# A pre-norm decoder block on eight cores: GpSimd turns V by the double angle and makes low halves of weights, under a new order of calls

## The chip, the cores and the metric

One Trainium2 chip, all 8 cores. The batch of 32 rows (128 tokens of width 512 each) is split, 4 rows a core; each core does the whole block for its rows and the cores exchange nothing. The metric is the device time of the slowest core in microseconds.

## The reference, cut to what matters

```python
def _L0_attn_ref(X, W_in, b_in, W_out, b_out, gamma, beta):   # X is already layer-normed
    Xn = _layernorm(X, gamma, beta)
    QKV = Xn @ W_in + b_in
    Q, K, V = jnp.split(QKV, 3, axis=-1)
    K = _rotary(K, ROT_DIM)          # first 256 of 512 columns are turned, by pairs
    V = _rotary(V, ROT_DIM)
    A = jnp.sum(_cos_sim(K) * _cos_sim(V), axis=-2)
    A = (1.0 - IDENTITY_WEIGHT) * A + IDENTITY_WEIGHT
    Y = A[:, None, :] * Q
    Y = Y @ W_out + b_out
    return Y + X
...
x = x + _L0_attn_ref(_layernorm(x), ...)
x = x + _L0_xattn_ref(_layernorm(x), ctx_512, ctx_512)   # 32 query heads, 8 key heads of 16
x = x + _L0_ffn_ref(_layernorm(x), ...)                  # 512 -> 2048 -> 512, gelu, 8 experts of rank 8, top 2
```

In the product of turned K and turned V, each pair of columns needs only the double angle: with (k1, k2) and (v1, v2) of a pair turned by the same angle, the two products of the pair are half the sum k1v1 + k2v2 plus or minus half of (k1v1 - k2v2) cos 2a - (k1v2 + k2v1) sin 2a.

## The kernel before

Everything that needs float32 precision is done by splitting: a scaled value is written as a float16 high half and a float16 low half, and three matmuls (high x high, high x low, low x high) stand for one. So each weight piece is loaded as float32 into a stage, ScalarE writes the scaled high half (`high_weights`, line 643) and VectorE the low half, value times scale minus high (`low_weights`, line 1013). There are 21 pieces: 0 to 3 keys and values of W_in, 4 to 7 its queries, 8 W_out, 9 the router and A1, 10 B2, 11 A2, 12 B1, 13 to 16 W1 (128 x 2048 each), 17 to 20 W2. Stages are reused, so SyncE's load of a later piece waits for the low half of the earlier one (`wait_split`).

The four batch rows of a core form two groups g of two rows b. For each group: statistics (`stats_x`), scales on GpSimd (`norm_scales`), the normed x (`norm_x`), turned by TensorE (`turn_xn`, line 1530), scaled by gamma and beta on ScalarE (`scale_xn`), split (`high_xn`, `low_xn`); projections `project_kv` (line 1567) and `project_q` (line 1585). Keys stay in PSUM; ScalarE copies V to SBUF (`keep_v`) and takes both norms (`kv_norms`). VectorE multiplies K by V and the swapped halves (`multiply_kv`), then by the tables of cos 2a and sin 2a (`fold_kv`, lines 1057 and 1058), which GpSimd makes from cos and sin in `double_angles`. GpSimd's `token_weights` makes the cosine-similarity weight of each token times a row of shares. `sum_tokens` (lines 1603 and 1605) sums over tokens with 6 + 2 float32 matmuls of 2 or 1 moving columns, each two records in the trace. Then `make_a`, `scale_q`, `split_qa`, `project_y` (line 1622) and `make_x1`. Cross attention follows: `make_query`, `turn_queries` (line 1650), `first_queries` and `second_queries` (the copies of its halves by VectorE and ScalarE), `scores_for_max` (line 1675), `take_max` (line 1102), `shifted_scores` (line 1695), `exps`, `weigh_values` (line 1711), `keep_values`, `turn_back`, `divide_values`, `add_attention`, `stats_x2`, `ffn_norm` on GpSimd, `make_h3` (line 1129). The network: `turn_h3`, `high_h3` and `low_h3`, `adapter_and_router`, 16 `hidden` chunks (line 1763), `first_hidden` and `second_hidden`, gelu on ScalarE, `low_weighted` on GpSimd (line 580), `second_down`, `sum_down`, `width_out` (line 1806), output. The network of group 0 runs with the cross attention of group 1 between its chunks.

Each engine takes its instructions in the order in which its program issues them, and that order is written out by hand, call by call, in a list for each of the five engines. A call waits only on semaphores, and whatever stands behind a waiting call on its engine waits too. `keep_warm(i, n)` issues n matmuls of the identity whose result nobody reads; 70 stand ahead of the first `turn_xn`, 27 behind the second.

## Time and profile before

| | us |
|---|---|
| median of 3 runs | 245.77 (244.28 to 247.76) |
| the profiled execution | 245.81 |
| its span on the slowest core (core 2) | 243.9 |
| spans of the eight cores | 237.9 to 243.9 |
| busy on core 2: TensorE, VectorE, ScalarE, GpSimd | 226.0, 169.7, 133.2, 52.2 |

The span is the time from the first to the last instruction of a core; the rest of the execution lies around it. The shares of busy time are averages over stages with different limits, so the stages are read one by one below. Engines in the rows: PE is TensorE, DVE VectorE, ACT ScalarE, POOL GpSimd, SP SyncE; "L643" is line 643 of the kernel.

### The profile page before, as it was taken

The page shows a single profiled execution, that of the slowest core. Times are in us where ns is not written, and L with a number is a line of the kernel's source. Part 1 is how long each engine was busy: PE and PEld are TensorE (multiplying, and loading weights), DVE is VectorE, ACT ScalarE, POOL GpSimd, SP SyncE. Part 2 cuts the span into 40 slices and gives each one's busy share as a digit, 9 for nine tenths or more (in the row PEclk, how much of TensorE's full clock was granted, in tenths as well). Part 3 has the DMA queues.
Part 4 walks back from the last instruction along what each step waited for, and adds up shares of the span by engine and source line. Part 5 has one row for each costly group of instructions (what it writes and reads, how often), then busy time and mean ns, then how long its engine had stood idle before and what let it go on. Part 6 is the DMA issues. An engine that isn't in the chain of part 4 may idle for free.

```text
span 243.9 us, 5131 instructions; the slowest of 8 cores (237.9 to 243.9 us)
## 1 busy us (share of the span) xinstructions
PE 226.0 (93%) x1961; PEld 153.6 (63%) x1961; DVE 169.7 (70%) x388; ACT 133.2 (55%) x278; POOL 52.2 (21%) x95
## 2 busy tenths in 40 slices
PE   6789999999998787499999999999999999999994
PEld 6634674566765432368889895444557868867651
DVE  3677757679765999676898889677796546445253
ACT  2395895259416876062988777743012765555320
POOL 6508910211000010200323324311100222222230
PEclk9999999999857999959999999999999999999999
DMA  6997004990089100540810000000002000000002
GB/s 144 280 320 209 0 7 106 186 251 0 3 192 315 55 0 0 194 154 0 276 70 4 0 3 3 1 0 3 0 3 86 0 3 1 3 0 4 0 0 86
DMA packets 10703, 18.06 MB, mean 74 GB/s; under 512 B 4020, under 2 KB 5044, under 8 KB 10040
## 3 DMA queue, kind: packets, MB, share of 16 engines
q1 hardware_dynamic: 10680, 17.75, 26.0%
q8 instruction: 15, 0.25, 0.4%
q14 instruction: 8, 0.07, 0.1%
HBM read 16.70 MB, written 1.05 MB: 73 GB/s over the span
## 4 chain that ended last, share of the span: by engine, by line
PE 74%; DVE 15%; POOL 3%; DMA 2%; ACT 2%; issue 2%; DVEq 0%; ACTq 0%; POOLq 0%
PE bank L1763 18%; PE bank L1806 16%; PE bank L1585 4%; PE bank L1783 3%; PE bank L1567 3%; PE bank L1650 3%; PE bank L1695 3%; DVE Qp L1102 3%; PE bank L1768 3%; PE bank L1769 3%; PE bank L1711 3%; DVE w L1013 3%; PE bank L1603 3%; DVE stat L1018 2%; DMA X<-in_x 2%; PE bank L1675 2%
## 5 line engine op out<-in xcount | busy, mean ns | idle before, releaser
L1763 PE MATMUL bank<-xnT_then_h3T,w 128*128 128x256 f16 x384 | 49.0, 282 | 0.0
L1806 PE MATMUL bank<-w_in_and_w_out_then_w,hs 128*128 128x512 f16 x192 | 45.8, 379 | 0.0
L580 POOL TENSOR_TENSOR ffn_scratch<-ffn_scratch 128x256 f16<-128x256 f32 x32 | 25.4, 805 | 88.0 <-ACT ffn_scratch L756 88.0
L1763 PEld LDWEIGHTS bank<-xnT_then_h3T,w 128*128 128x128 f16 x384 | 38.2, 101 | 5.8
L749 ACT ACTIVATE OUT<-bank,cols 128x256 f32<-128x256 f32 x64 | 28.6, 469 | 23.0 <-PE bank L1769 17.8
L1806 PEld LDWEIGHTS bank<-w_in_and_w_out_then_w,hs 128*128 128x128 f16 x192 | 18.0, 98 | 18.4 <-issue 1.6
L1205 DVE TENSOR_TENSOR ffn_scratch<-OUT,rhoB 128x256 f32<-128x256 f32 x32 | 14.7, 458 | 20.8 <-ACT OUT L749 13.2
L1102 DVE TENSOR_REDUCE Qp<-bank 128x4 f32<-128x512 f32 x32 | 20.0, 684 | 0.3 <-PE bank L1675 0.3
L1219 DVE TENSOR_TENSOR hs<-ffn_scratch,hs 128x256 f16<-128x256 f32 x32 | 13.9, 433 | 8.0 <-ACT hs L760 7.8
L1013 DVE SCALAR_TENSOR_TENSOR w_in_and_w_out_then_w<-region_b,w_in_and_w_out_then_w 128x1024 f16<-128x1024 f32 (+2 forms) x13 | 16.4, 1281 | 1.4 <-ACT w_in_and_w_out_then_w L643 1.3
L1768 PE MATMUL bank<-zT,lb1h 128*128 128x256 f16 x64 | 16.3, 273 | 0.0
L1769 PE MATMUL bank<-zT,lb1l 128*128 128x256 f16 x64 | 16.3, 273 | 0.0
L517 POOL TENSOR_TENSOR nrm<-mv,small 128x1 f32<-128x1 f32 x8 | 1.5, 189 | 65.2 <-DVE mv L1020 65.2
L1215 DVE SCALAR_TENSOR_TENSOR ffn_scratch<-OUT,ffn_scratch 128x256 f32<-128x256 f32 x32 | 14.2, 445 | 1.4
L756 ACT ACTIVATE ffn_scratch<-ffn_scratch 128x256 f16<-128x256 f32 x32 | 12.2, 410 | 4.7 <-PE bank L1784 4.2
L760 ACT ACTIVATE hs<-ffn_scratch 128x256 f16<-128x256 f32 x32 | 12.9, 412 | 3.4 <-DVE ffn_scratch L1215 3.4
L643 ACT ACTIVATE w_in_and_w_out_then_w<-region_b 128x2048 f16<-128x2048 f32 (+2 forms) x9 | 12.8, 1435 | 0.9 <-DMA region_b<-in_w2t 0.6
L1567 PE MATMUL bank<-w_in_and_w_out_then_w,xnT_then_h3T 128*128 128x512 f16 x48 | 11.0, 380 | 1.1 <-DVE xnT_then_h3T L1034 1.1
L1524 PE MATMUL bank<-idb 128*128 128x128 f16 x113 | 9.4, 263 | 2.0 <-POOL idb L510 2.0
L1567 PE MATMUL bank<-w_in_and_w_out_then_w,region_b 128*128 128x512 f16 x48 | 10.9, 379 | 0.0
L1018 DVE BATCH_NORM_STATS2 stat<-X 128x6 f32<-128x512 f32 x12 | 8.2, 687 | 3.5 <-DMA X<-in_x 3.4
L1650 PE MATMUL bank<-idf,Qp 128*128 128x128 f32 x64 | 9.4, 295 | 1.3 <-DVE Qp L1102 0.9
(227 smaller groups left out, 446.5 us busy)
## 6 DMA issues: line engine op xcount, KB each, us to landing
region_b<-in_w2t SPq DMA_DIRECT2D x4, 1024.0 KB, 7.7
hs<-in_w1t SPq DMA_DIRECT2D x3, 1024.0 KB, 6.7
X<-in_x SPq DMA_DIRECT2D x2, 512.0 KB, 8.5
hs<-in_w_in SPq DMA_DIRECT2D x2, 512.0 KB, 7.3
region_b<-in_w_in SPq DMA_DIRECT2D x2, 512.0 KB, 11.2
region_b<-in_w_out SPq DMA_DIRECT2D x2, 512.0 KB, 13.5
region_b<-in_b1t SPq DMA_DIRECT2D x2, 512.0 KB, 7.2
region_b<-in_w1t SPq DMA_DIRECT2D x1, 1024.0 KB, 9.8
```

The costliest lines, as they stand in the source:

```text
L580: pool.tensor_tensor(t2s[:, s, 1, :], T2[:, s, :], t2s[:, s, 0, :], ALU.subtract).then_inc(t2_lo.sem, 1)
L749: act.activation(out[:, c % 2, :], HB[g][c][:, 0:T], ACT.Gelu_apprx_tanh, bias=b1c[:, c:c + 1], scale=1.0 / (SX * SW)).then_inc(done.sem, 1)
L1013: low = dve.scalar_tensor_tensor(as_made(i, lo[:, cs]), by_pair(i, staged(i, rows)[:, cs]), scale, as_made(i, hi[0:rows, cs]), ALU.mult, A ...
L1102: dve.tensor_reduce(Qp[:, b, :, u, DH:DH + 1], AB[1 + u % 4][:, :].rearrange("p (h t) -> p h t", h=HPG), AX.X, ALU.max, negate=True).then_ ...
L1205: dve.tensor_tensor(T2[:, s, :], H2[:, s, :], rhoB[:, :], ALU.mult).then_inc(t2_rdy.sem, 1)
L1215: dve.scalar_tensor_tensor(HS[:, s, :], H1[:, s, :], SH, T2[:, s, :], ALU.mult, ALU.add).then_inc(hs_rdy.sem, 1)
L1567: mm(out[h][:, :], xnT[g][:, xp, k, bs], w_in[:, wp, k, (1 + h) * D:(2 + h) * D], start=(k == 0 and xp == 0 and wp == 0), stop=False, skip ...
L1650: last = pe.transpose(AB[1 + half][:, h * P:(h + 1) * P], Qp[:, b, h, 4 * half:4 * half + 4, :].rearrange("p u e -> p (u e)"), idf[:, :])
L1763: mm(HB[g][c][:, 0:T], w1[:, wp, k, cs], h3T[:, xp, k, :], start=(k == 0 and (xp, wp) == PASSES[0]), stop=False, skip_group_check=True)
L1768: mm(HB[g][c][:, 0:T], lb1h[:, cs], zT[:, k, :], start=False, stop=False, skip_group_check=True)
L1769: return mm(HB[g][c][:, 0:T], lb1l[:, cs], zT[:, k, :], start=False, stop=True, skip_group_check=True)
L1806: mm(bank[:, :], hs[:, xp, c, b * S:(b + 1) * S], w2[:, wp, c, :], start=(c == 0 and (xp, wp) == PASSES[0]), stop=False, skip_group_check= ...
```

## The change

1. `turn_v` (new, GpSimd): the kept V is multiplied by the tables and added up, V cos 2a + swapped V (-+ sin 2a), into `turned_v`. `double_angles` doubles its sine table for it and is called earlier. `multiply_kv` waits for it and multiplies K by V and K by the turned V; `fold_kv` is gone. `sum_tokens` has 4 + 2 matmuls instead of 6 + 2, the shares 7 columns instead of 11.
2. Pieces 13 to 16: ScalarE first scales the stage in place (`scale_weights`, float32 to float32), then writes the high half from it; GpSimd makes the low half by a plain subtraction in four quarters of 128x512 (`low_split`); VectorE no longer does.
3. The lists of calls of all five engines are in another order, and the number of `keep_warm` calls differs.

```diff
+        turned_v = routing[:, 0:GB * ROT].rearrange("p (b n) -> p b n", b=GB)
...
+        POOL_PIECES = [W_OUT + 5, W_OUT + 6, W_OUT + 7, W_OUT + 8]
...
         def wait_split(eng, n):
-
-            eng.wait_ge(s_lo, n)
+            by_pool = sum(i < n for i in POOL_PIECES)
+            if n > by_pool:
+                eng.wait_ge(s_lo, n - by_pool)
+            if by_pool:
+                eng.wait_ge(s_lo_p, by_pool)
...
+            load_rope()
+            load_columns()
             load_x(0)
             load_piece(0)
-            load_columns()
             load_piece(1)
...
-                pool.tensor_tensor(sin, ffn_scratch[:, 0:ROT], ffn_scratch[:, ROT:2 * ROT], ALU.subtract).then_inc(s_tables, 1)
+                tab.step(pool.tensor_tensor(sin, ffn_scratch[:, 0:ROT], ffn_scratch[:, ROT:2 * ROT], ALU.subtract))
+                tab.link(pool.tensor_tensor(cos, cos, cos, ALU.add))
+
+            def turn_v(g, b):
+
+                pool.wait_ge(v_kept.sem, v_kept.count(g, b + 1))
+                v, by_cos = KV[g][:, b, 1, 0:ROT], turned_v[:, b, :]
+                by_sin = KV[g][:, b, 0, 0:ROT]
+                if g:
+
+                    pool.wait_ge(kv_used.sem, kv_used.count(0, b + 1))
+                tab.step(pool.tensor_tensor(by_cos, v, sin, ALU.mult))
+                for o in range(2):
+                    tab.step(pool.tensor_tensor(by_sin[:, o::2], v[:, 1 - o::2], cos[:, o::2], ALU.mult))
+                tab.wait()
+                pool.tensor_tensor(by_cos, by_cos, by_sin, ALU.add).then_inc(v_turned.sem, 1)
...
+            def low_split(i, part, parts):
+                rows, n = pieces[i][3].shape[0], pieces[i][1][-1] // parts
+                cs = slice(part * n, (part + 1) * n)
+                pool.wait_ge(s_hi, i + 1)
+                low = pool.tensor_tensor(pieces[i][3][:, cs], staged(i)[:, cs], pieces[i][2][:, cs], ALU.subtract)
+                if part == parts - 1:
+                    low.then_inc(s_lo_p, 1)
...
             keys_ones()
+            value_padding()
+            double_angles()
+            norm_scales(0)
             query_padding()
-            norm_scales(0)
             norm_scales(1)
-            double_angles()
+            turn_v(0, 0)
+            turn_v(0, 1)
             token_weights(0, 0)
...
+            def scale_weights(i):
+                act.wait_ge(s_stage[slot_of[i]], stage_count(i))
+                act.activation(staged(i), staged(i), ACT.Copy, scale=pieces[i][4]).then_inc(s_scaled, 1)
+
             def high_weights(i):
+                if i in POOL_PIECES:
+                    act.wait_ge(s_scaled, POOL_PIECES.index(i) + 1)
+                    act.activation(pieces[i][2], staged(i), ACT.Copy).then_inc(s_hi, 1)
+                    return
...
                 dve.wait_ge(norms.sem, norms.count(g, 2 * (b + 1)))
+                dve.wait_ge(v_turned.sem, v_turned.count(g, b + 1))
                 k, v = KV_B[g][b][0], KV[g][:, b, 1, :]
                 l1.link(dve.tensor_tensor(KV[g][:, b, 0, :], k[:, :], v[:, :], ALU.mult))
-                for o in range(2):
-                    last = dve.tensor_tensor(v[:, o:ROT:2], k[:, 1 - o:ROT:2], v[:, o:ROT:2], ALU.mult)
-                last.then_inc(kv_used.sem, 1)
...
+                dve.tensor_tensor(v[:, 0:ROT], k[:, 0:ROT], turned_v[:, b, :], ALU.mult).then_inc(kv_used.sem, 1)
...
-                even_odd = [(prod[:, 0, 0:ROT], 1, 1), (prod[:, 1, ROT:2 * ROT], 3, 5), (prod[:, 1, 0:ROT], 7, 9)]
+                even_odd = [(prod[:, 0, 0:ROT], 1, 1), (prod[:, 1, 0:ROT], 3, 5)]
```

The new order of calls, where the prediction speaks of it:

- SyncE: rope, columns, x(0), piece 0, 1, 2, x(1), 3, the key and value biases, 7, 4, 5, 6, 8, the query bias, 9, the output bias, keys, 10, values, 12, 11, 13, rows, 14 and on as before.
- GpSimd: after `token_weights(0, 1)` come `turn_v(1, 0)`, `query_norm(0, 0)`, `token_weights(1, 0)`, `turn_v(1, 1)`, `low_split` 13 quarter 0, `token_weights(1, 1)`, 13 quarter 1, `query_norm(0, 1)`, 13 quarters 2 and 3, then 14 (1, 3), 15 (3), 14 (0), 15 (1, 2, 0), `ffn_norm(0, 0)`, 16 (2, 3, 0, 1), `ffn_norm(0, 1)`, both `query_norm` of group 1, `low_weighted` of chunks 0 to 2, 14 (2), and the rest.
- ScalarE, from `second_queries(0, 0, 0)`: `kv_norms(1, 0)`, high 10, `make_base(0, 1)`, `make_base(1, 0)`, high 11, high 12, `make_base(1, 1)`, `keep_v(1, 1)`, scale 13, high 13, `kv_norms(1, 1)`, `second_queries(0, 0, 1)`, `exps` 0 to 3, `scale_q(1, 0)`, `exps` 4 to 7, `scale_q(1, 1)`, `keep_values(0, 0)`, `second_queries(0, 1, 0)`, scale 14, scale 15, high 14, high 15, scale 16, `second_queries(0, 1, 1)`, `keep_values(0, 1)`, `exps` of row 1, 0 to 3, high 16, and so on.
- VectorE: `multiply_kv(0, 1)` stands right behind `multiply_kv(0, 0)`, ahead of `low_xn(1, 0)`; the low halves of 13 to 16 are gone.
- TensorE: `turn_xn(0, 0)`, 20 warming matmuls, `turn_xn(0, 1)`, 10 more, then `project_kv`; `shifted_scores(0, 0, 0)` stands ahead of `sum_tokens(1, 0)` and `shifted_scores(0, 0, 1)` ahead of `sum_tokens(1, 1)`; four `hidden` chunks stand ahead of `turn_routing(0)` instead of three; one `keep_warm(2, 8)` instead of two. From there on the calls of all engines are the same ones in another order.

## Rows read from the trace of the kernel before

**Rows 1.** The view of the cores: span and mean granted clock.
```profile
core 0: 238.5 us, clock 0.983
core 2: 243.9 us, clock 0.963
```

**Rows 2.** Windows, core 2: stretch; length, PE, PEld, DVE, ACT, POOL busy; clock, DMA.
```profile
22.00:66.00 44.00, 43.33 (x332) 28.44 (x331) 31.98 (x66) 27.71 (x54) 12.35 (x26) 1.00 0.40 81
66.00:76.00 10.00, 10.00 (x48) 6.62 (x46) 5.42 (x4) 3.78 (x8) 0.00 (x0) 0.51 0.81 172
76.00:102.00 26.00, 19.02 (x182) 9.50 (x180) 23.49 (x44) 15.57 (x25) 1.46 (x4) 1.00 0.23 87
102.00:112.00 10.00, 8.52 (x57) 6.70 (x58) 5.96 (x26) 4.84 (x9) 0.73 (x2) 0.66 0.42 158
112.00:240.00 128.00, 127.63 (x1209) 90.11 (x1207) 88.60 (x209) 68.47 (x162) 27.52 (x38) 1.00 0.06 22
```

**Rows 3.** The chain that ended last, core 2: start us, us, engine, tile, line.
```profile
88.41 6.61 DVE w L1013 x3
...
101.37 0.56 DVE XN L1129
```

**Rows 4.** Timelines: core 2 (two rows), then core 0; start, us, engine, line.
```profile
60.75 1.09 PE L1650 MATMUL bank<-idf,Qp 128*128 128x128 f32 x8
...
76.73 1.18 PE L1675 MATMUL bank<-kT,ffn_scratch 16*128 16x128 f32 x32 [0.29 <-issue]
...
59.96 1.09 PE L1650 MATMUL bank<-idf,Qp 128*128 128x128 f32 x8
...
71.67 1.17 PE L1675 MATMUL bank<-kT,ffn_scratch 16*128 16x128 f32 x32 [0.37 <-ACT ffn_scratch L705]
...
96.24 0.55 DVE L1129 TENSOR_SCALAR XN<-X,mv,nrm 128x512 f32<-128x512 f32 x1 [0.81 <-POOL nrm L518]
```

**Rows 5.** Timeline of SyncE's queue on core 2, the start.
```profile
0.74 0.43 SPq L424 DMA_DIRECT2D X<-in_x  x1
...
1.73 0.42 SPq L421 DMA_DIRECT2D cols<-in_cols  x1
...
8.16 0.61 SPq L443 DMA_DIRECT2D rope<-in_rope  x1
```

**Rows 6.** Timeline of GpSimd on core 2.
```profile
2.02 0.95 POOL L538 MEMSET kT<- 128x1024 f32 x1
...
8.32 0.19 POOL L528 TENSOR_TENSOR nrm<-mv,small 128x2 f32<-128x2 f32 x1 [3.61 <-DVE mv L1020]
...
26.38 1.05 POOL L553 TENSOR_TENSOR rope<-rope 128x256 f32<-128x256 f32 x1
27.51 0.73 POOL L554 TENSOR_TENSOR rope<-ffn_scratch 128x256 f32<-128x256 f32 x1
...
29.41 0.94 POOL L544 MEMSET vx<- 128x1024 f32 x1
```

**Rows 7.** Windows of line 1524 alone, core 2: length, PE and PEld busy (records), clock.
```profile
3.00:3.50 0.50, 0.50 (x8) 0.50 (x6) 1.00 1.00 295
...
8.00:8.50 0.50, 0.50 (x13) 0.50 (x10) 1.00 0.99 312
```

**Rows 8.** Timeline of TensorE on core 2, a token sum's first part.
```profile
61.87 1.57 PE L1603 MATMUL bank<-wv,region_b 128*128 128x2 f32 x12
```

**Rows 9.** Timeline of ScalarE on core 2.
```profile
76.53 1.50 ACT L693 ACTIVATE region_b<-bank,bqa,acol 128x128 f32<-128x128 f32 x4
...
80.83 1.93 ACT L643 ACTIVATE w<-hs 128x2048 f16<-128x2048 f32 x1
```

**Rows 10.** Line 580 (ns: min/median/max), then timelines of GpSimd and VectorE, core 2.
```profile
L580 POOL TENSOR_TENSOR ffn_scratch<-ffn_scratch x32: 666/670/3388, 117.2 to 233.7; 128x256 f16<-128x256 f32 x32
...
149.41 4.02 POOL L580 TENSOR_TENSOR ffn_scratch<-ffn_scratch 128x256 f16<-128x256 f32 x2 [5.62 <-ACT ffn_scratch L756]
...
149.91 2.35 DVE L1013 SCALAR_TENSOR_TENSOR w_in_and_w_out_then_w<-region_b,w_in_and_w_out_then_w 128x1024 f16<-128x1024 f32 x2
```

More of the change, by code:

```diff
@@ L807, in _ @@
             exps(0, 0, 3)
+            scale_q(1, 0)
             exps(0, 0, 4)
@@ L1335, in _ @@
             make_x1(1, 0)
-            make_x1(1, 1)
             low_h3(0, 0)
@@ L1397, in _ @@
             weigh_hidden(0, 10)
+            weigh_hidden(0, 11)
             low_sum(0, 8)
```

670 lines of the change are left out of this document (332 added, 338 removed).

## The prediction

> **What bounds the kernel now.** First the spans by core: core 2 sets the time with 243.9 us at a granted clock of 0.963; core 0, with the same instructions, needs 238.5 us at 0.983 [rows 1]. The profiled execution took 245.81 us, 1.9 us more than its span, and lies 0.04 us from the median (245.77), so I reckon on core 2's trace and add 1.9 us.
>
> Then the windows of core 2 [rows 2]. From 112 us TensorE is busy 127.63 of 128 us: that half is matmul work, and another order of it can give back 0.4 us at most. From 22 to 66 us it is busy 43.33 of 44 us. Slack is in two places. From 76 to 102 us TensorE is busy 19.02 of 26 us while VectorE is busy 23.49: here VectorE decides. And in two stretches the granted clock is at the lower level (1.2 GHz instead of 2.4): 0.51 over 66 to 76 us, 0.66 over 102 to 112 us.
>
> Last the chain [rows 3]: it begins with the load of x, its statistics, GpSimd's scales and the turned x; from 88.41 us three low halves of first-layer weights on VectorE (6.61 us, the pieces 14 to 16), and from 101.37 us the normed h3 on which the network waits.
>
> **What the clock costs.** The same step, the second batch row's scores for the maximum, starts on core 2 at 76.73 us and on core 0 (clock 1.00 there) at 71.67; the turned queries before, at 60.75 and 59.96 us, are only 0.8 us apart [rows 4]. So the low clock of 66 to 75 us costs core 2 5.06 - 0.79 = 4.3 us. That is most of a 2% effect (4.9 us, about what a measurement of this kernel tells from no change), and my forecast must say whether it stays.
>
> **The change part by part.**
>
> Start. SyncE now issues the rotary table and the columns ahead of x: 0.61 + 0.42 us plus gaps, so x is issued 1.1 us later [rows 5]. GpSimd makes the value padding (0.94 us) and the double angles ahead of the first scales [rows 6]. It is free after the keys' memset near 3.0 us, after the padding near 4.1; five operations of 1.05, 1.05, 1.05, 0.73 and, for the new doubling, 0.73 to 1.05 us end at 9.0 to 9.8 us, if the table lands by 4.8. Statistics of x would be ready at 8.32 + 1.1 = 9.4. Both are near; the scales slip by 1.1 us, at most 1.5. On cores whose x landed earlier the GpSimd term is 3 us, but those are not the slowest. Next, the 70 warming matmuls ahead of the turned x go. They ran at 8 per half microsecond until 7.5 us and at 13 after [rows 7], though the granted clock reads 1.00 throughout. In the new order this slow stretch starts with the turns themselves: the first four transposes take 1.1 instead of 0.67 us (their pace in the ratio 13 to 8), +0.4, and the first projection may begin slow, 0 to 1.2 us, I take 0.4. Start: +1.9 us. The wait for it is TensorE's, with everything queued behind.
>
> Turning V. GpSimd's turn takes 1.05 + 2 x 0.6 + 0.73 to 1.05 us, some 3.1 us a batch row [rows 6] (the halves estimated as half a 1.05 us multiply plus 0.1); VectorE loses the two folds and one of the two half multiplies, 0.8 us each time. Two turns and the first token weights finish near 34.8 us, by when TensorE, through the four query projections, arrives at 34.1: +0.7 us, and VectorE's second multiply, the low x and the first token sum's columns all queue behind the second turn. Against this each token sum has 8 of 12 records: 1.57 us becomes about 1.1 [rows 8], -0.44 us each. The sum of group 1 is also moved behind the first shifted scores. Walking the queues on, I find that scores at the same 63.9 us as now: the +1.9 us is absorbed by that move (2.0 us of matmul work no longer ahead of it), the shorter sums (-0.9 by then) and the +1.0 us of waits. Bounds of this step: -0.9 us (no waits) to +2 us (make_x1 now waits for make_base, which ScalarE issues behind another weight piece).
>
> 66 to 76 us. The second token sum of group 1 is shorter by 0.9 us at half clock. But ScalarE now issues scale_q(1,0) and scale_q(1,1) (1.5 us each [rows 9]) and a key-value copy ahead of second_queries(0,1,0): +1.5 us on the scores of the second row. VectorE's low half of piece 13 (2.3 us) ends no chain here.
>
> 76 to 102 us. VectorE loses 6.6 us on the chain [rows 3] and all of the fold work. What is late next is ScalarE: between the two second_queries it used to run 2 scalings of 1.93 us [rows 9] and now runs five passes, 9.3 us with their overlap, beside 8.4 us of scores, maxima and turns. From 73.9 it is through at 82.9, against 82.4 for the scores, so ScalarE decides by 0.5 us. Behind it stand the exponentials, high_weights(16) and then GpSimd's queue. GpSimd's quarter is the 128x512 form of the 128x256 subtract, which takes 0.67 us alone [rows 10]; with a fixed part of 0.19 us (the 2-element operation of [rows 6]) that is 1.15 to 1.34 us. Eleven quarters stand between the end of high_weights(14), near 79.3 us on a core at full clock, and ffn_norm(0,1), and two norms of 0.75 us: 79.3 + 11 x 1.25 + 0.75 = 93.8, ready before the statistics (96.1). VectorE operations that meet a quarter wait up to one quarter; I count two on the chain, 1.2 us, in that 96.1. h3 of the second row then starts at 97.0 us on a core at full clock. Core 0's comes at 96.24 [rows 4], which with core 2's 0.8 us is 97.04. So in the same clock state this whole front comes out even: VectorE's relief is spent on ScalarE, GpSimd and the wait for each other. Taken apart on core 2: +1.5 (ScalarE), -1.5 (the rest of the relief), -0.9 (token sum).
>
> 102 us on. The four hidden chunks stand ahead of the routing turn instead of three; the routing is ready 5.3 us after the router, four chunks take 5.24: even. After 112 us the order is new on all engines; TensorE has nothing to gain beyond 0.4 us; piece 14's last quarter (1.25 us) sits in GpSimd's pauses of 2 to 5 us. I take +0.3, bounds -0.4 and +3.
>
> **Sum** on core 2: +1.9 - 1.9 + 1.5 - 1.5 - 0.9 + 0.3 = -0.6 us: 245.2 us, with the clock falling as it does now. With the single steps at their ends (start 0.7 to 2.7 us, the second step -0.9 to +2, the last -0.4 to +3), not all at once, this case alone spans 242.5 to 249.
>
> **A rule against the change.** A GpSimd subtract of 256 columns that takes 0.67 us alone took most of 4.02 us (two of them) while VectorE ran two low halves of 1.2 us back to back beside it, both with two inputs in SBUF [rows 10]. The Trainium skill (SBUF — State Buffer, section "SBUF: two separate sides") states this as a rule: VectorE and GpSimd share a port pair that one holds for a whole instruction while the other waits, for VectorE operations with two SBUF inputs or in a two-port mode; by that rule the trace agrees. It is the mechanism of the second rival.
>
> **The rivals.**
> *The clock stays up (faster).* What ran before the fall near 65 us was a token sum with 2-column matmuls [rows 8]; there are a third fewer now, and the shifted scores separate them. If the slowest core then keeps 2.4 GHz through 66 to 76 us, the 4.3 us come back: 245.2 - 4.3 = 240.9. For it: cores 0 and 1 already do so. Against: TensorE still idles 1.5 us near 72, and all eight cores must escape. If moreover ScalarE's half microsecond is not binding and more of the 6.6 us comes through, 239. Chance 0.24 in all.
> *GpSimd becomes the bound (slower).* In place of VectorE's wait, h3 of the second row waits for eleven quarters. They decide from (96.1 - 80.05) / 11 = 1.46 us a quarter; every 0.1 us more costs 1.1 us. At the pace of the 1.05 us multiply (1.9 us for 512 columns) that is +4.8 us, and with VectorE's two-input operations between them or high_weights(14) late by 1 us 250.5 to 252. For it: exclusion as above, and quarters issued without a pause. Against: VectorE's own work in 80 to 97 us reads mostly PSUM. Chance 0.16.
> *The second half's order stalls (slower).* It is full, so each wait of TensorE there is paid; 32 chunks at 0.1 to 0.15 us each give +3 to +5 us, 249. Chance 0.10.
> *The change doesn't relieve what it says:* VectorE's relief ends on ScalarE's five passes. That is my own forecast's core, chance 0.50.
>
> **How the numbers follow.** Likeliest: 245.2 us (0.50). The range takes in the clock rival (240.9) and the milder end of the GpSimd rival (250.5): 240.5 to 250.5. Faster by over 2% means under 240.85: 0.18 from the clock rival, which centres there, and 0.05 from the low tail of the likeliest, 0.23. Slower by over 2% means over 250.7: 0.10 from GpSimd, 0.04 from the order, 0.05 from the high tail, 0.19. Within: 0.58.
>
> **What would show it.** Right: first projection near 16 us (now 14.2); shifted scores of row 0 near 64; TensorE idle before the scores of row 1; VectorE busy under 18 of 26 us at 76 to 102; a GpSimd quarter of 1.15 to 1.35 us; second-row h3 near 97 us on cores at full clock; 127 us of TensorE work after it. Wrong: quarters above 1.46 us, ffn_norm(0,1) waiting for quarters; a full-clock stretch on all cores; TensorE pauses after 112 us; the start slipping over 3 us.

## The result and the profile after

The changed kernel took 264.88 us, the median of four executions (264.55 to 265.44), against 245.03 (243.29 to 247.76) for the kernel before: a ratio of 1.0823, 95% interval 1.0772 to 1.0875. The prediction was 245.2 us, range 240.5 to 250.5, with 0.19 on slower by over 2%. It was wrong.

All that follows turns on one number of the cores view, the granted clock. First that view of the changed kernel (its profiled execution took 264.55 us), which answers to [rows 1].

```profile
core 0: 260.8 us, clock 0.871
core 1: 261.6 us, clock 0.871
core 2: 259.6 us, clock 0.875
core 3: 261.2 us, clock 0.871
core 4: 262.7 us, clock 0.870
...
core 6: 259.8 us, clock 0.881
```

No core is above 0.881, where the kernel before had 0.963 to 0.986. The page's row of forty slices says where it lies; each digit is the clock in tenths, one slice is 6.6 us here and 6.1 us in the kernel before. First the changed kernel, then the kernel before.

```profile
PEclk9999888888865888868888888888999999999999
```

```profile
PEclk9999999999857999959999999999999999999999
```

The 8s are a level of their own. The windows of core 4 (columns as in [rows 2]) read 1.00, then 0.81, then 1.00 again (the long windows mix it with other levels):

```profile
18.00:20.00 2.00, 2.00 (x11) 0.88 (x9) 2.00 (x3) 1.97 (x6) 0.00 (x0) 1.00 0.93 324
20.00:22.00 2.00, 2.00 (x11) 0.91 (x10) 1.55 (x7) 2.00 (x4) 0.20 (x2) 1.00 1.12 310
22.00:24.00 2.00, 2.00 (x10) 0.83 (x9) 0.73 (x2) 2.00 (x4) 1.77 (x5) 0.93 1.26 117
24.00:26.00 2.00, 2.00 (x11) 1.20 (x11) 1.97 (x3) 0.14 (x1) 1.54 (x3) 0.81 1.13 193
...
22.00:66.00 44.00, 44.00 (x274) 25.63 (x272) 25.97 (x45) 27.52 (x52) 16.11 (x32) 0.82 0.40 85
66.00:76.00 10.00, 9.16 (x70) 6.92 (x64) 7.95 (x12) 5.60 (x10) 9.34 (x12) 0.79 0.35 113
76.00:102.00 26.00, 23.66 (x166) 12.15 (x164) 12.78 (x29) 20.93 (x28) 9.00 (x11) 0.70 0.22 79
102.00:112.00 10.00, 7.79 (x50) 4.18 (x50) 6.80 (x16) 3.53 (x7) 5.21 (x6) 0.81 0.01 2
...
190.00:240.00 50.00, 49.88 (x399) 35.54 (x398) 28.48 (x79) 21.14 (x55) 8.26 (x12) 1.00 0.03 12
```

From about 23 to 182 us the clock of this core stands at 0.81 of full speed (with falls to half speed inside it). All eight cores have the stretch; it begins at 20 to 21 us on cores 0 to 3 and at 23 us on cores 4 to 7, and lasts 159 to 163 us. The level lies between the two of [rows 2]. The record of a matmul is longer in it: a 128x256 matmul of the first layer has a mean of 305 ns from 120 to 180 us and of 273 ns from 190 us on (the two rows below, core 4), a 128x512 matmul 435 and 379 ns, and 379 ns is also its duration in the kernel before. So the 20 us are lost along a stretch and not in one step.

```profile
L1803 PE MATMUL bank<-xnT_then_h3T,w 128*128 128x256 f16 x151 | 21.9, 305 | 0.0
...
L1803 PE MATMUL bank<-xnT_then_h3T,w 128*128 128x256 f16 x168 | 20.5, 273 | 0.0
```

The chain agrees: PE now has 88% of it, 74% before. Of [rows 3] the low halves on VectorE are gone from it; the other row, the normed h3 of the second batch row, now comes at 109.78 us (101.37 before).

```profile
109.78 0.56 DVE XN L1180
```

What decides the rest is this: ratios here are taken over executions in which neither die (cores 0 to 3, cores 4 to 7) lags behind the other, but an execution in which both dies share the low clock passes as undisturbed, and so the two kernels were compared at different clocks. The clocks of the kernel before were kept for its profiled execution alone, but its slowest execution took 247.76 us, and every limited core counted below needs over 254 us. The counts below are by core: "limited" is a core whose mean clock in an execution is at or below 0.92.

### The profile page after: what moved, and what is told of

The parts are those of the page before. It is cut to its first block, busy times and chain, and to the rows that moved or that the text cites. A ratio compares the mean times of both kernels' runs of the same rounds, so it can differ in the third digit from the quotient of the medians.

```text
span 262.7 us, 4978 instructions; the slowest of 8 cores (259.6 to 262.7 us)
## 1 busy us (share of the span) xinstructions
PE 239.5 (91%) x1870; PEld 156.6 (60%) x1870; DVE 162.8 (62%) x369; ACT 140.7 (54%) x282; POOL 79.1 (30%) x128
## 3 DMA queue, kind: packets, MB, share of 16 engines
HBM read 16.70 MB, written 1.05 MB: 68 GB/s over the span
## 4 chain that ended last, share of the span: by engine, by line
PE 88%; DVE 4%; DMA 3%; ACT 2%; issue 1%; POOL 1%; DVEq 0%; SPq 0%; POOLq 0%; ACTq 0%
PE bank L1803 18%; PE bank L1846 16%; PE bank L1610 9%; PE bank L1628 5%; PE bank L1735 4%; PE bank L1715 4%; PE bank L1690 4%; PE bank L1751 3%; PE bank L1823 3%; PE bank L1808 3%; PE bank L1809 3%; PE bank L1662 3%; DMA X<-in_x 3%; PE bank L1573 2%; DVE Qp L1153 2%; PE bank L1643 2%
## 5 line engine op out<-in xcount | busy, mean ns | idle before, releaser
L1803 PE MATMUL bank<-xnT_then_h3T,w 128*128 128x256 f16 x384 | 51.8, 293 | 0.0
L609 POOL TENSOR_TENSOR ffn_scratch<-ffn_scratch 128x256 f16<-128x256 f32 x32 | 23.6, 746 | 90.8 <-ACT ffn_scratch L813 90.8
L1846 PE MATMUL bank<-w_in_and_w_out_then_w,hs 128*128 128x512 f16 x192 | 47.3, 389 | 0.0
L1803 PEld LDWEIGHTS bank<-xnT_then_h3T,w 128*128 128x128 f16 x384 | 39.7, 105 | 7.3
L599 POOL TENSOR_TENSOR w<-hs,w 128x512 f16<-128x512 f32 x12 | 15.8, 1330 | 15.0 <-ACT w L697 15.0
L1270 DVE TENSOR_TENSOR hs<-ffn_scratch,hs 128x256 f16<-128x256 f32 x32 | 15.2, 486 | 6.9 <-ACT hs L817 6.7
L1809 PE MATMUL bank<-zT,lb1l 128*128 128x256 f16 x64 | 17.4, 289 | 0.0
L1573 PE MATMUL bank<-idf,XN 128*128 128x128 f32 x24 | 4.8, 337 | 13.7 <-DVE XN L1090 12.7
L1610 PE MATMUL bank<-w_in_and_w_out_then_w,region_b 128*128 128x512 f16 x48 | 13.3, 436 | 0.0
L1573 PEld LDWEIGHTS bank<-idf,XN 128*128 128x128 f32 x24 | 3.3, 172 | 14.9 <-issue 14.9
```

Of the source, the lines that this page charges most:

```text
L599: low = pool.tensor_tensor(pieces[i][3][:, cs], staged(i)[:, cs], pieces[i][2][:, cs], ALU.subtract)
L609: pool.tensor_tensor(t2s[:, s, 1, :], T2[:, s, :], t2s[:, s, 0, :], ALU.subtract).then_inc(t2_lo.sem, 1)
L1270: dve.tensor_tensor(hs[:, 1, c, :], HS[:, c % 2, :], hs[:, 0, c, :], ALU.subtract).then_inc(hs_lo.sem, 1)
L1610: mm(out[h][:, :], xnT[g][:, xp, k, bs], w_in[:, wp, k, (1 + h) * D:(2 + h) * D], start=(k == 0 and xp == 0 and wp == 0), stop=False, skip ...
L1803: mm(HB[g][c][:, 0:T], w1[:, wp, k, cs], h3T[:, xp, k, :], start=(k == 0 and (xp, wp) == PASSES[0]), stop=False, skip_group_check=True)
L1809: return mm(HB[g][c][:, 0:T], lb1l[:, cs], zT[:, k, :], start=False, stop=True, skip_group_check=True)
```

## The experiments

The runs form five groups, each on one chip with the kernel before beside it. Groups 1 to 3 were on three chips, 4 and 5 on a fourth, 15 minutes apart; on which chip the result was taken is not on record. Medians in us; in brackets the number of executions. Of the executions of the kernel before, 2 of 13 had limited cores in group 1, all in groups 3 and 4, and 4 of 13 in group 5.

| group, chip | kernel before: median, limited cores | changed kernel: median, limited cores |
|---|---|---|
| the result | 245.03 (4), none (by the times) | 264.88 (4), 28 of 32 |
| 1, first chip | 246.33 (13), 6 of 104 | variants only |
| 2, second chip | 247.55 (19), 0 of 152 | 247.37 (10), 0 of 80 |
| 3, third chip | 264.12 (25), 156 of 200 | 265.10 (10), 80 of 80 |
| 4, fourth chip | 263.89 (13), 86 of 104 | 264.61 (8), 64 of 64 |
| 5, fourth chip | 247.00 (13), 10 of 104 | not run |

**1. Warming matmuls back in the changed kernel.** The first theory was the cold start: the change drops the 70 matmuls that ran while x was loading.

```diff
+            keep_warm(3, 10)      # seven times
             turn_xn(0, 0)
```

> The changed kernel with the 70 small warming matmuls of the kernel before put back ahead of its first turned x. Theory (cold start): what costs the time is that TensorE did nothing until 12.7 us and all eight cores then started heavy work at once, after which the granted clock stood at 0.81 from about 21 to 182 us; with the 70 warming matmuls back the clock never shows 0.81 and the time is 243 to 248 us. Rival (denser work): the new order and the work moved to GpSimd bring the clock down or cost the time themselves; the time stays at 262 to 267 us. Rival (mixed): 0.81 goes but part of the loss stays, 250 to 258 us.

Measured: 264.52 us (263.17 to 278.35, 6 executions), 20 of 48 cores limited, always in neighbouring pairs. The 28 others had a mean span of 239.3 us. So the cold start fell as a theory: with the warming matmuls back, all 6 executions had limited cores, against 2 of 13 of the kernel before on the same chip. The rival of denser work is half borne out. Its time was met, and something in the changed kernel brings the level more often here; but its new order and work don't cost the time themselves, since cores that kept their clock were 1.6 us faster than those of the kernel before (241.0, 98 cores, same group).

**2. The kernel before without them.**

```diff
-            keep_warm(3, 10)      # seven times
             turn_xn(0, 0)
```

> The kernel before without its 70 warming matmuls, nothing else changed. Theory (cold start): the granted clock falls to 0.81 on all eight cores soon after 20 us and stays there for some 160 us, as in the changed kernel; the time is 260 to 266 us. Rival (denser work of the changed kernel): no 0.81, the first turned x and projections some 0.4 to 1 us slower, 245 to 247 us.

Measured: 262.11 us (245.12 to 278.09, 12 executions); 8 executions had limited cores, 24 of 96; the other four had a median of 246.63. The profiled one fell to 0.81 at 36 us on cores 0 and 1 alone and left it at about 196, again some 160 us. Neither theory holds as stated: the level comes to two or four cores and not in every execution. But it came in 8 of 12 executions here and in 2 of 13 with the warming matmuls in place, on the same chip, so what the kernel does has a part in how often it comes.

**3 and 4. Twenty warming matmuls; x first.** Two `keep_warm(3, 10)` ahead of the turned x; and, for the fourth, SyncE's order:

```diff
-            load_rope()
-            load_columns()
             load_x(0)
             load_piece(0)
+            load_rope()
+            load_columns()
```

> The changed kernel with 20 instead of 70 warming matmuls ahead of its first turned x. Cold start theory: if any activity just ahead is enough, 243 to 248 us and no 0.81; if the amount counts, 0.81 stays and the time is 260 to 266 us, or it is held for a shorter stretch and lies between. Rival (denser work): 262 to 267 us, and the same for 70.

> The changed kernel with x(0) and the first weight piece loaded ahead of the rotary angles and the columns again, and still no warming matmuls. Cold start theory: x lands about 1.1 us earlier, everything moves up by that, the clock still stands at 0.81 for some 160 us, 262 to 266 us. Rival (the late x and the order of the first loads bring the clock down): no 0.81, 243 to 248 us.

Measured: 266.49 us (4 executions, 12 of 32 cores limited, the others 239.9 us) and 269.30 us (4, 14 of 32, the others 242.0). Neither removes 0.81: all 8 executions had limited cores. With those of experiment 1 that is 14 of 14 executions of the changed kernel's variants against 2 of 13 of the kernel before, side by side on one chip. The x-first order also starts later: its first projections come at a mean of 18.8 us, 16.5 in the changed kernel. There the double angles, which stand ahead of the scales on GpSimd, wait 3.78 us for a table that lands later, while the statistics of x were there at 6.0 us (core 6).

**5. The changed kernel again.** The same file, rounds beside the kernel before.

> The changed kernel itself, beside the kernel before on one chip. Counted per execution: on how many cores the mean granted clock lies below 0.92, which is what a stretch of some 160 us at 0.81 gives, and the span of the cores that keep 1.00. Theory (the opening trips it): 0.81 on two to eight cores in nearly every execution, 262 to 270 us, against at most 2 in 10 executions of the kernel before; cores that keep 1.00 have spans of 236 to 244 us, as the prediction had them. Rival (chance of one chip): 0.81 is as rare as in the kernel before, and the median falls to 243 to 247 us.

Measured on the second chip: 247.37 us (245.40 to 248.82, 10 executions) against 247.55 (19). The ratio is 1.0071, interval 1.003 to 1.0112. No core of either kernel was limited. This was the rival's outcome ("chance of one chip"), and the turning point. Its trace shows the level nonetheless, for a few microseconds on cores 0 to 3 (here core 0, windows) and not at all on cores 4 to 7:

```profile
20.00:22.00 2.00, 2.00 (x11) 0.87 (x9) 0.55 (x2) 2.00 (x5) 1.76 (x5) 1.00 1.14 264
22.00:24.00 2.00, 2.00 (x11) 1.12 (x10) 1.97 (x3) 0.32 (x1) 1.64 (x4) 0.81 1.24 155
...
28.00:30.00 2.00, 2.00 (x14) 1.28 (x13) 0.16 (x1) 1.24 (x4) 1.70 (x4) 0.88 0.00 0
30.00:32.00 2.00, 2.00 (x21) 1.78 (x20) 0.95 (x2) 1.91 (x6) 1.92 (x4) 1.00 0.00 0
```

**6 to 8. The openings exchanged.** The changed kernel with the opening of the kernel before (loads, GpSimd's order, TensorE's first calls); the kernel before with the changed opening; the kernel before with TensorE's part of it alone. The last one's edit:

```diff
-            keep_warm(3, 10)      # seven times
-            turn_xn(0, 0)
-            turn_xn(0, 1)
-            keep_warm(3, 9)       # three times
+            turn_xn(0, 0)
+            keep_warm(3, 10)      # twice
+            turn_xn(0, 1)
+            keep_warm(3, 10)
...
-            project_kv(0, 1, 2)
             turn_xn(1, 0)
-            turn_xn(1, 1)
+            project_kv(0, 1, 2)
             project_kv(0, 0, 3)
+            turn_xn(1, 1)
```

> The changed kernel with the opening of the kernel before: its 70 warming matmuls, its order of the two turned x and the first projections, its order of the first loads, and its places of the double angles and of the third and fourth weight piece; everything from the turning of V on is the changed kernel's. The fall to 0.81 began at 20 to 24 us in all profiled executions of the changed opening, so only what lies ahead of it can cause it. Theory (the opening trips it): 0.81 in at most 3 of 10 executions, median 243 to 247 us. Rival (the work behind the opening, or its load on GpSimd and ScalarE, trips it): 0.81 in more than half of them, median above 260 us.

> The kernel before with the opening of the changed one (no warming matmuls ahead, angles and columns loaded first, double angles first on GpSimd, the changed order of the first projections). Theory (the opening trips it): 0.81 in more than half of the executions, median above 260 us. Rival (the work behind the opening): 0.81 in at most 3 of 10, median 245 to 248 us.

> The kernel before with TensorE's opening of the changed one alone: no 70 warming matmuls, 20 and 10 small ones around the second turned x in place of 27 behind it, and thirty and twelve projection matmuls around one turned x in place of thirty-six and then two turned x. Without the 70 alone 8 of 12 executions had cores at 0.81. Theory (TensorE's own opening is enough): 0.81 in more than half, above 260 us. Rival (the loads and the later x matter too): as in the kernel before, at most 3 of 10, 245 to 248 us.

Measured on the second chip, no core limited in any: 249.27 us (6), 247.98 (4), 247.18 (10). For the cause of the long stretch they told nothing, since that chip doesn't hold it; as tests of the steps they did. The first is 0.8% slower than the changed kernel. Its trace gives the reason: with the opening of the kernel before, GpSimd makes the double angles behind the second scales, from 22.3 to 27.8 us on core 6, where the changed kernel has them at 7.4 us (core 4 of experiment 5), and the two turns of V and the value padding stand behind them. TensorE waits 3.39 us for the first token weights. The row of its core 6:

```profile
35.47 1.61 PE L1643 MATMUL bank<-wv,KV 128*128 128x2 f32 x8 [3.39 <-POOL wv L585]
```

So GpSimd's new order belongs to the V part of the change, and the early load of the table belongs to that order (the wait of 3.78 us in experiment 4); neither can be judged alone. All three profiles show a short stretch at 0.81 on cores 0 to 3, and where the projections start earlier it comes earlier: core 0 of the last starts them at 14.15 us and falls just before 20 us, core 0 of the changed kernel starts at 15.67 and falls at 22.

**9 to 11. A second time.** The kernels of 1, 5 and 6 on the third chip.

> The changed kernel with the 70 warming matmuls back, a second time. So far 22 of 26 executions of kernels without them, or with the changed work, had cores at 0.81 on the first chip, 2 of 13 of the kernel before; none of 49 on the second chip. Theory A (the chip decides whether 0.81 can come, the kernel how often): on a chip where no execution shows 0.81 this kernel is at 244 to 246.5 us, 0.5 to 1% under the kernel before, since its cores that kept 1.00 had a mean span of 239.3 us against 241.0 before; on a chip where 0.81 comes, more than half of its executions have it, above 260 us. Theory B (the kernel alone decides): 0.81 in nearly every execution again.

> The changed kernel itself once more, for the count. Theory A: on a chip without 0.81, 246 to 248.5 us, like the kernel before within 1%; on a chip with it, 0.81 in more than half of the executions, 262 to 270 us, where the kernel before has it in at most 3 of 10. Theory C (0.81 comes to every kernel alike and the first counts were chance): the shares of the two kernels are alike.

> The changed kernel with the opening of the kernel before, a second time. On a chip without 0.81 it should be at 248 to 251 us again and tells nothing of the cause. On a chip with it: if the opening decides how often 0.81 comes, at most 3 of 10 executions have it; if the work behind the opening does, more than half.

Measured: 265.70 us (10 executions, 80 of 80 cores limited), 265.10 (10, 80 of 80) and 267.02 (10, 80 of 80); the kernel before beside them 264.12 (25), limited in every execution. Ratios: 1.0042 (0.9996 to 1.0089), 1.0011 (0.9967 to 1.0055) and 1.0102 (1.0058 to 1.0146). The half of theory A that says the chip decides held; its guess that the kernel before would be spared (at most 3 of 10) failed outright. The opening doesn't prevent it either. The rest of theory A, that the kernel decides how often, has for it 80 of 80 cores against 156 of 200; but as some core was limited in every execution of both, the times hardly differ.

**12. The low halves back on VectorE.** GpSimd makes none, ScalarE converts straight from the stage (the calls of `low_split` and `scale_weights` go as well):

```diff
-        POOL_PIECES = [W_OUT + 5, W_OUT + 6, W_OUT + 7, W_OUT + 8]
+        POOL_PIECES = []
...
             split_qa(1, 0)
+            low_weights(13)
...
             make_h3(0, 0)
+            low_weights(14)
+            low_weights(15)
+            low_weights(16)
             divide_values(0, 1, 0)
```

> The changed kernel with the four weight pieces of the first layer made as in the kernel before: ScalarE converts straight from the stage with its scale, VectorE makes the low halves behind its query and score work, GpSimd makes none. The prediction put the relief of VectorE from 76 to 102 us at 1.5 us. If that holds, the cores that keep 1.00 have a mean span 1 to 2 us over the changed kernel's 241.5 us (the low halves land on VectorE again, some 4.9 us of work). Rival (the relief is hidden, since ScalarE and the chain of first queries bound that stretch): within 0.5 us. Rival (the low halves on GpSimd are late and hold back the first layer): 1 us or more under it.

Measured on the third chip: 271.03 us (4 executions, all cores limited) against 265.10. The mean span is 268.0 us (32 cores) against 261.7 (80), so taking these pieces from VectorE is worth 6.3 us at this place of the order, nearly all of the 6.6 us that they stand in the chain of [rows 3]; the 1.5 us of the prediction was what other waits would leave of it. None of the three expected sizes met it. They were stated for cores at full clock, and here there was none, so that this size holds for the level of 0.81 alone. The chain of its core 4 shows them between two steps of attention, as in [rows 3]:

```profile
102.86 0.55 DVE XN L1160
103.40 6.61 DVE w L1054 x3
110.01 0.18 DVE rl L1145
```

**13 and 16. Both kernels on one chip, with the kernel before profiled.**

> The kernel before, profiled on the same chip as the changed one. Theory D (0.81 follows the first dense projections and the chip decides how long it holds): where the changed kernel's profile shows 0.81, this one shows it too on some cores, from 4 to 8 us after their first projection (that is from 17 to 21 us), for the same length as there (about 7 us on the second chip, about 160 us on the first and third), and both have about the same time. Theory E (something in the changed kernel alone brings it): this one stays at 1.00 from 14 to 60 us on all cores and is 15 us faster or more.

> The changed kernel beside the kernel before and the two variants on one chip. Theory D: within 1% of the kernel before among executions with the same number of cores at 0.81, so 264 to 266 us against 262 to 265, or 246 to 248.5 us against 245 to 248.5. Theory E: 15 us or more over it.

Measured on the fourth chip: 264.87 us (4 executions) for the kernel before run as an experiment, 264.61 (8) for the changed kernel; against the kernel before's other 13, 1.0024 (0.9987 to 1.0061). This is theory D in the time, in the length of the stretch (160 us) and in that both kernels have it. The delay was longer than it said on most cores: the fall comes at 20 to 21 us on all eight, 6 to 9 us after their first projections. The kernel before's own trace (core 4, windows) has the same stretch, from 20 to 180 us, and its page row is close to that of the changed kernel:

```profile
18.00:20.00 2.00, 2.00 (x11) 0.90 (x10) 1.52 (x2) 2.00 (x4) 1.76 (x4) 1.00 1.01 354
20.00:22.00 2.00, 1.94 (x11) 1.00 (x9) 1.32 (x3) 0.59 (x2) 1.84 (x4) 0.82 0.89 253
22.00:24.00 2.00, 2.00 (x12) 1.05 (x11) 1.97 (x3) 0.00 (x0) 2.00 (x3) 0.81 0.22 64
...
178.00:180.00 2.00, 2.00 (x21) 1.43 (x20) 1.11 (x4) 1.50 (x4) 0.00 (x0) 0.81 0.00 0
180.00:182.00 2.00, 2.00 (x20) 0.70 (x18) 1.92 (x4) 0.00 (x0) 0.00 (x0) 0.98 0.03 8
```

```profile
PEclk9998868688866888758888888889999999999999
```

That settles what the 20 us were: the level itself. The same file takes 245 us without it and 264 with it, and where both kernels have it they take the same time to within 1%. It does not settle why a kernel meets the level. In this group both did in every execution; on the first chip the variants of the changed kernel did in 14 of 14 and the kernel before in 2 of 13, so there the kernel had a part.

**14. Projections thinned** by small matmuls of the identity behind each of the first eight pieces.

```diff
             project_kv(0, 0, 0)
+            keep_warm(4, 10)      # and so behind the next seven
```

> The changed kernel with ten small matmuls of the identity behind each of the first eight pieces of projection (some 0.56 us each, 4.5 us in all). Theory D with the dense wide matmuls as the trigger: the fall to 0.81 comes some us later or on fewer cores; if it stays away from a chip that holds it for 160 us, the time there is 244 to 250 us instead of 265. If those small matmuls count like the wide ones, the fall stays where it is and the time rises by 1 to 4.5 us. On a chip without long holds: 248 to 251 us.

Measured: 268.91 us median of 5 executions that lie far apart, 251.04 to 273.72; 10 of 40 cores limited, where the changed kernel had 64 of 64. It makes 0.81 rarer and pays for it: its cores at full clock need 244.7 us, 3 more than the changed kernel's 241.5 in experiment 5, and one limited pair, which 4 of the 5 executions had, is enough to lose.

**15. TensorE busy from the start.** 180 small matmuls ahead of the turned x.

```diff
+            keep_warm(3, 10)      # eighteen times
             turn_xn(0, 0)
```

> The changed kernel with 180 small warming matmuls ahead of the first turned x, so that TensorE works almost without a gap from about 2 us on. Theory F (the step from an idle TensorE to full work brings 0.81): 0.81 stays away or comes to fewer cores, 244 to 250 us on a chip that holds it long. Theory D (the wide matmuls bring it): it comes where it comes in the changed kernel, 4 to 8 us after the first projection, 264 to 267 us on a chip that holds it long, 246 to 249 us on one that doesn't.

Measured: 249.09 us (248.60 to 249.32, 4 executions), no core of 32 limited, in the group in which the kernel before was limited in 13 of 13 executions and the changed kernel in 8 of 8. Against the kernel before there: 0.9435, interval 0.9322 to 0.9548. It is the only version that beat both while they were limited. What the long row of small matmuls changes is not shown: it also delays the first projection, to 18.0 us in the mean against 16.4 (experiment 16). Core 4, TensorE's timeline and windows:

```profile
2.01 11.77 PE L1567 MATMUL bank<-idb 128*128 128x128 f16 x180 [2.01 <-POOL idb L516]
13.62 0.60 PE L1573 MATMUL bank<-idf,XN 128*128 128x128 f32 x4
```

```profile
18.00:24.00 6.00, 5.99 (x28) 2.38 (x26) 4.28 (x10) 5.97 (x12) 1.62 (x5) 1.00 0.99 224
24.00:44.00 20.00, 19.70 (x124) 12.30 (x124) 14.14 (x21) 14.37 (x31) 10.63 (x19) 1.00 0.24 49
```

**17 and 18. The kernel before with its pauses filled** (17: 80 and 45 small matmuls in place of 70 and 27), **and with 180 ahead** (18).

```diff
             keep_warm(3, 10)      # seven times in the kernel before
+            keep_warm(3, 10)      # 17: once more; 18: eleven times more
             turn_xn(0, 0)
             turn_xn(0, 1)
             keep_warm(3, 9)       # three times in the kernel before
+            keep_warm(3, 9)       # 17: twice more; 18: not
```

> The kernel before with 80 small matmuls ahead of its turned x and 45 behind it, in place of 70 and 27, so that the pauses of TensorE there (0.7 to 1.8 us and 1.1 us) are nearly filled and little is delayed. Theory F1 (a pause of TensorE just ahead of the wide matmuls is what matters): on a chip where the kernel before has cores at 0.81, these come to fewer than half of the cores, 246 to 250 us. Theory F2 (what matters is how long TensorE has worked with small matmuls ahead of the wide ones: 12 us and more in the steady version of the changed kernel, 7 here): 0.81 comes as in the kernel before, 263 to 266 us. On a chip without 0.81: within 1% of the kernel before.

> The kernel before with 180 small matmuls ahead of its turned x, as in the steady version of the changed kernel; its x is turned some 4 us later by that. If a long steady stretch of small matmuls keeps 0.81 away from any of these kernels (F2), no or few cores show it and the time is 248 to 252 us, against 264 for the kernel before on such a chip. If the changed kernel's own order was needed for it, 0.81 comes as in the kernel before, 266 to 270 us. On a chip without 0.81: 249 to 252 us, 1 to 2% slower than the kernel before.

Measured in group 5, on the fourth chip again, where the kernel before was now limited in only 4 of 13 executions (10 of 104 cores, 247.00 us): 246.80 us (10 executions, 4 of 80 cores limited; ratio 1.0000, 0.9955 to 1.0045) and 268.23 us (4 executions, 12 of 32 cores limited in three of them, 251.64 in the other). So 180 small matmuls don't keep 0.81 away from every kernel; experiment 15 stands for the changed kernel in that group alone, and why it was spared is open. Between 1 limited execution of 10 and 4 of 13 nothing can be told.

## Why the prediction was wrong

**The step that failed** is the condition on which the sum stood: "245.2 us, with the clock falling as it does now". It assumed that the changed kernel would be timed at the clock levels of the one trace shown. It knew two levels, priced the fall at 66 to 76 us, and its rival on the clock went upward only. The level of 0.81 was in no row of before, had no rival and no share of the range. Neither had the chance that the change brings the clock down more often: the variants of the changed kernel met the level in 14 of 14 executions on the first chip, the kernel before in 2 of 13. The level is worth 19.6 us to the kernel before (mean span 260.0 us in experiment 13 against 240.3 in the trace before) and 20.5 to the changed one (261.4 against 240.9), each time between a trace on one chip and a trace on another.

A page of the Trainium skill describes such a level (TensorE: Matmul & The Clock Gate, section "Seeing it yourself"): a peak-current limiter takes a whole die to 13/16 of full clock once three of its cores run dense matmuls, and holds it there while the load lasts. By that rule the traces agree in the level (13/16 is 0.81). Two things differ, and the measurement decides. The limit came by neighbouring pairs as well as by dies (in experiments 1 to 4 most executions had two or four limited cores); and it ended while TensorE worked on, after 4 to 8 us on the second chip and after 159 to 164 us in every other trace that has it.

**The steps, clock for clock.** The comparison that answers to the sum is the trace before against a trace of the changed kernel with most of its time at full clock, experiment 5. Means over eight cores, from the timelines (us), where the sum was made for core 2; the last column is from experiments 13 and 16, both at 0.81.

| milestone | before | changed | step | predicted | step at 0.81 |
|---|---|---|---|---|---|
| first projection | 12.87 | 16.73 | +3.9 | +1.9 | +3.6 |
| first shifted scores | 62.94 | 64.42 | -2.4 | -1.9 | -3.2 |
| scores of row 1 | 74.33 | 76.39 | +0.6 | +0.6 | +1.5 |
| h3 of row 1 | 99.00 | 99.40 | -1.7 | -1.5 | -1.3 |
| end of span | 240.34 | 240.90 | +0.2 | +0.3 | +0.9 |
| sum | | | +0.6 | -0.6 | +1.5 |

*Start.* Mis-sized: 3.9 us in the mean for 1.9. On core 2, for which the sum was made, it is 2.4 (14.19 to 16.64 us). On the four cores whose x landed early in the kernel before (1, 3, 4 and 7) it is 4.6 to 5.6, as x is early on none of them now. The order on GpSimd was not the reason: on core 4 its five operations took 0.61 to 0.72 us, not 1.05, and it sat idle for 3.05 us until the statistics were there. x itself is later: its statistics start at 7.91 us in the mean, 5.11 before, so 2.8 us where the queue of [rows 5] gives 1.1. The rest is TensorE's: from its first turn to the first projection it needs 4.7 us, 3.7 before; the predicted +0.4 and +0.4 were for this. Core 4 of experiment 5, GpSimd and then TensorE:

```profile
6.74 0.61 POOL L561 TENSOR_TENSOR rope<-rope 128x256 f32<-128x256 f32 x1
10.40 0.19 POOL L534 TENSOR_TENSOR nrm<-mv,small 128x2 f32<-128x2 f32 x1 [3.05 <-DVE mv L1081]
...
31.28 0.73 POOL L571 TENSOR_TENSOR routing<-KV,rope 128x256 f32<-128x256 f32 x1
31.96 1.00 POOL L573 TENSOR_TENSOR KV<-KV,rope 128x128 f32<-128x128 f32 x2
33.04 0.73 POOL L575 TENSOR_TENSOR routing<-routing,KV 128x256 f32<-128x256 f32 x1
```

```profile
12.65 1.09 PE L1573 MATMUL bank<-idf,XN 128*128 128x128 f32 x4 [12.65 <-DVE XN L1090]
...
17.14 3.19 PE L1610 MATMUL bank<-w_in_and_w_out_then_w,xnT_then_h3T 128*128 128x512 f16 x14
```

*Turning V.* The turn took 2.5 us for most rows, not 3.1 (the first row of core 4 took 3.1). The token sum's first part went from 1.58 us (core 0 before) to 1.10 us (core 7 of experiment 5), as predicted. The step is -2.4 us where -1.9 was forecast. But the start was later by more than that, so the shifted scores come 1.5 us later than before in the mean (1.1 on core 2), and not at the same time as forecast.

*66 to 76 us.* The mean of +0.6 met the forecast in part by luck, since it mixes clocks: over this stretch three of eight cores had at least 0.8 of full clock in the kernel before and five in experiment 5. At like clocks the step is larger. From the first shifted scores to the scores of row 1, cores that keep 1.00 need 8.6 us before (0 and 1) and 10.1 after (5 and 7), +1.4; cores near half speed need 12.9 (2, 6 and 7) and 13.7 to 14.0 (0, 4 and 6), +0.8 to +1.1, where +0.6 was forecast. Of the terms, the token sum gave 0.7 us at half clock (2.56 to 1.87 us), not 0.9; ScalarE's +1.5 was not measured by itself. Core 0 before, then core 7 of experiment 5, which answer to [rows 4]:

```profile
63.05 1.14 PE L1695 MATMUL bank<-KV,kT 17*128 17x512 f32 x8
...
64.32 1.14 PE L1735 MATMUL bank<-KV,kT 17*128 17x512 f32 x8 [0.84 <-ACT KV L762]
...
74.39 1.17 PE L1715 MATMUL bank<-kT,ffn_scratch 16*128 16x128 f32 x32
```

*76 to 102 us.* Right in size, 0.2 us off, and at either clock: from the scores of row 1 to its h3, 24.6 us on cores 0 and 2 before, 23.0 to 23.1 on cores 0 and 7 of experiment 5. VectorE is busy 17.18 of 26 us (under 18 predicted), a GpSimd quarter takes 1.16 us (1.15 to 1.35), h3 of row 1 starts at 97.39 and 96.50 us on the two cores at full clock (near 97). Of experiment 5, first the windows of core 4, which answer to [rows 2], then its quarters (ns: min/median/max), then h3 on core 7, which answers to [rows 4]:

```profile
66.00:76.00 10.00, 10.00 (x53) 6.16 (x53) 4.65 (x10) 7.06 (x17) 4.38 (x4) 0.59 0.63 209
76.00:102.00 26.00, 19.74 (x174) 10.35 (x173) 17.18 (x35) 18.41 (x21) 14.17 (x15) 0.96 0.01 2
...
112.00:240.00 128.00, 126.07 (x1190) 87.99 (x1188) 89.51 (x205) 67.77 (x162) 25.94 (x37) 1.00 0.07 24
```

```profile
L599 POOL TENSOR_TENSOR w<-hs,w x12: 1147/1159/1342, 61.7 to 120.2; 128x512 f16<-128x512 f32 x12
```

```profile
97.39 0.55 DVE L1180 TENSOR_SCALAR XN<-X,mv,nrm 128x512 f32<-128x512 f32 x1 [0.93 <-POOL nrm L524]
```

Experiment 12 adds to this: at the level of 0.81 the low halves alone are worth 6.3 us. That this stretch gains only 1.7 (1.3 at 0.81) suggests that the rest of the new order spends most of it. The prediction named ScalarE's five passes for that; it is argued and not shown, as no run took them out alone.

*After 112 us.* No stall of the second half's order came: TensorE is busy 126.07 of 128 us on core 4, 127 predicted, and from h3 of row 1 to the end the kernel needs 141.5 us in the mean, 141.3 before.

*The rivals.* The clock stayed up on two of eight cores (5 and 7 of experiment 5, spans 238.4 and 237.9 us), and the slowest, core 0 with 243.5 us, kept its fall: 0.53 at 66 to 76 us, and 0.59 on core 4 in the row above. GpSimd didn't become the bound: quarters have a median of 1.16 us and a longest of 1.35, under the 1.46 from which it would decide, so the waits that the port rule foresees had no price in experiment 5. The order of the second half didn't stall.

So the mechanism by mechanism account came out at +0.6 us instead of -0.6, with a start that was 2 us too large and smaller misses that went the other way. On one chip it is 247.37 against 247.55 us, a ratio of 1.0071, and on two others, where both kernels are limited, the ratios 1.0011 and 1.0024 have intervals that include 1. Compared at one clock the change makes no difference that 2% can tell. That part is shown.

What the change does to the chance of the level is the other part. In groups 3 and 4 the changed kernel has more limited cores (80 of 80 and 64 of 64, against 156 of 200 and 86 of 104), at no cost that can be told, since the slowest core is limited either way. In group 1 its variants were limited in 14 of 14 executions against 2 of 13, and that is the picture of the result (4 of 4 against 0 of 4), worth 18 to 20 us. So the slowdown of the result is best read as the kernel and the chip together; the changed kernel as it stands was not run in group 1, and which part of the change raises the chance stays open.

## What to carry to other kernels

Before a difference between two kernels on all cores is explained, compare the granted clock of each core in both; if one has a level that the other lacks, run both again on one chip, side by side, before any theory about the edit. A forecast for such a kernel needs a case for a clock level that its one trace doesn't show, here 8% wide. Then ask how often each version meets the level, for that can be an effect of the edit too. And steps are to be checked as differences of milestones over all cores, and core by core where their clocks differ: a span alone would have called this account wrong by 20 us, when no step was off by more than 2.

## What the runs showed of the hardware

- A third level of TensorE's clock, 0.81 of full speed, beside 1.2 and 2.4 GHz. In experiments 5 to 8, 13 and 16 the fall came 4 to 9 us after a core's first 128x512 projection: at 19 to 21 us where these start at 12 to 15 us (6, 8 and 13), at 20 to 23 us where they start at 15 to 18 us (5, 7 and 16). The two cores of a pair (0 and 1, 2 and 3, and so on) fell within 0.5 us of each other, though their first projections lay up to 2.3 us apart. In experiment 2 it came 23 us after them. In the windows of the fall shown above TensorE was busy 1.94 to 2.00 of 2 us, and 2.00 at the return.
- How long it holds goes with the chip: 4 to 8 us on the second, and 159 to 164 us on the first, third and fourth, whether it began at 20 us or, as in experiment 2, at 36 us. On one chip it also changed in time: the same kernel was limited in 13 of 13 executions and, 15 minutes later, in 4 of 13.
- Six executions lasted 278 to 282 us with two or four cores at a mean of 0.80 to 0.81, also in the kernel before (278.14, 281.69); none of them was profiled.
- What brings the fall is open. No warming matmuls (70 or 20), order of loads or order of the opening kept it away from the changed kernel; taking the 70 out of the kernel before made it more frequent on the first chip (8 of 12 executions against 2 of 13). Thinning the projections made it rarer (10 of 40 cores); 180 small matmuls ahead kept it away from the changed kernel (0 of 32) and not from the kernel before (12 of 32, on the same chip 15 minutes later).
